# A last value product placed behind the next step's first score product, with VectorE's work of a step reordered and cut in pieces

### What does this kernel compute?

```python
def _L0_xattn_ref(inputs_q, inputs_kv, Wq, Wk, Wv, Wo):
    ...
    q = (inputs_q @ Wq).reshape(b, sq, H, HD) * (1.0 / np.sqrt(HD))
    k = (inputs_kv @ Wk).reshape(b, skv, H, HD)
    v = (inputs_kv @ Wv).reshape(b, skv, H, HD)
    scores = jnp.einsum('bqhd,bkhd->bhqk', q, k)
    attn = jax.nn.softmax(scores, axis=-1)
    ctx = jnp.einsum('bhqk,bkhd->bqhd', attn, v).reshape(b, sq, H * HD)
    return ctx @ Wo
...
x = x + _L0_xattn_ref(_layernorm(x, axis=-1), ctx_2048, L0_xattn_Wq, L0_xattn_Wk, L0_xattn_Wv, L0_xattn_Wo)
x = x + _L0_attn_ref(...)
x = x + _L0_ffn_ref(...)
```

### Which lines change?

TensorE runs the seventh value product of step k - 2, which waits for a sum of VectorE, after the first score product of step k + 1 and no longer at the end of step k. VectorE makes that sum (`value_sum_d`) before the first low part of the probabilities and no longer after it. The low part of a context chunk is made in three pieces at three places, its first at the start of the step; the three operations of a quantizing piece are spread over the step, the last at its end. ScalarE's high part of a chunk moves from early in a step to the end of the step before, and its two alpha operations move behind the high parts of the probabilities. GpSimd's block sums start one step earlier than the chunk's split, when TensorE has finished the second bank of scores (s2), and the loads of a chunk are issued at another place. The waits on `ctx_lo` count three pieces to a chunk (left out below where only that changes).

```diff
...
-            def sum_t(j):
+            def sum_t(j, at=None):
                 pool.wait_ge(in_ctx, 64 * (j + 1))
+                if at is not None:
+                    pool.wait_ge(s2_done, at + 1)
                 for dst, a, b in ((T1, B12, B11), (T2, B22, T1), (T3, B22, B12), (T4, B21, T2)):
...
             for k in range(NS):
-                found = prep_at(k)
-                if found is not None:
-                    sum_t(found)
+                found = prep_at(k + 1)
                 if k:
                     sums(k - 1)
+                if found is not None:
+                    sum_t(found, k)
                 if k == ABS_AT + 2 * WP + 1:
...
                     q_copy(ii)
-                split_hi(k)
                 if 0 <= k - ABS_AT < 2 * WP:
...
                     value_e_u(k - LAG)
-                if visit(k):
-                    for g, h in enumerate(heads_of(k)):
-                        last = nc.scalar.activation(alpha[:, h:h + 1], nmax_of(k, g, 1), ACT.Exp, bias=nmax_of(k, g), scale=-1.0)
-                    last.then_inc(al_done, 1)
                 hi_part(k, V22, 3, 0)
...
                 hi_part(k, S4, 1, 4)
+                if visit(k):
+                    for g, h in enumerate(heads_of(k)):
+                        last = nc.scalar.activation(alpha[:, h:h + 1], nmax_of(k, g, 1), ACT.Exp, bias=nmax_of(k, g), scale=-1.0)
+                    last.then_inc(al_done, 1)
                 if ii < NP:
                     q_hi_part(ii)
+                split_hi(k + 1)
...
-            def split_lo(k):
+            PIECES = ((0, 3), (3, 2), (5, 2))
+            def split_lo(k, n):
                 c = prep_at(k)
...
                     return
+                at, m = PIECES[n][0] * BLK, PIECES[n][1] * BLK
                 v.wait_ge(ctx_hi, c + 1)
-                nc.vector.scalar_tensor_tensor(t_part(c, 1), stage[:, 0:7 * BLK], CTX_SCALE, t_part(c, 0), ALU.mult,
-                                               ALU.subtract).then_inc(ctx_lo, 1)
+                nc.vector.scalar_tensor_tensor(t_part(c, 1)[:, at:at + m], stage[:, at:at + m], CTX_SCALE,
+                                               t_part(c, 0)[:, at:at + m], ALU.mult, ALU.subtract).then_inc(ctx_lo, 1)
...
-            def prob_sums(k):
-                for n, (dst, a, b, op) in enumerate(((S1, V21, V22, ALU.add), (S3, V21, V11, ALU.subtract),
-                                                     (S2, S1, V11, ALU.subtract), (S4, S2, V12, ALU.subtract))):
-                    if n == 0:
-                        v.wait_ge(exp_done[0], k + 1)
-                        if k:
-                            v.wait_ge(lo_done, 5 * k)
-                        else:
-                            v.wait_ge(q_lo, 2)
-                    if n == 1:
-                        v.wait_ge(exp_done[1], k + 1)
-                    if n >= 2:
-                        v.wait_ge(p_sum, 4 * k + n - 1 + (n == 3))
-                    nc.vector.tensor_tensor(prob_part(k, dst), prob_part(k, a), prob_part(k, b), op).then_inc(p_sum, 1)
+            def prob_sum(k, n):
+                dst, a, b, op = ((S1, V21, V22, ALU.add), (S3, V21, V11, ALU.subtract),
+                                 (S2, S1, V11, ALU.subtract), (S4, S2, V12, ALU.subtract))[n]
+                if n == 0:
+                    v.wait_ge(exp_done[0], k + 1)
+                    if k:
+                        v.wait_ge(lo_done, 5 * k)
+                    else:
+                        v.wait_ge(q_lo, 2)
+                if n == 1:
+                    v.wait_ge(exp_done[1], k + 1)
+                if n >= 2:
+                    v.wait_ge(p_sum, 4 * k + n - 1 + (n == 3))
+                nc.vector.tensor_tensor(prob_part(k, dst), prob_part(k, a), prob_part(k, b), op).then_inc(p_sum, 1)
...
-            def quant(n):
+            def quant(k, m):
+                if not 0 <= k - QUANT_AT < 4 * WP or (k - QUANT_AT) % 2:
+                    return
+                n = (k - QUANT_AT) // 2
                 piece = wst[:, (n % 2) * D:(n % 2 + 1) * D]
-                m = n // WP
-                v.wait_ge(in_w[n % 2], 16 * (WP + n // 2 + 1))
-                nc.vector.tensor_scalar(piece, piece, wsc[:, 4 + m:5 + m], MAGIC, ALU.mult, ALU.add).then_inc(w_step, 1)
-                v.wait_ge(w_step, 2 * n + 1)
-                nc.vector.tensor_scalar(piece, piece, -MAGIC, 1.0, ALU.add, ALU.min).then_inc(w_step, 1)
-                v.wait_ge(w_step, 2 * n + 2)
-                if n >= 2:
-                    v.wait_ge(out_w[n % 2], 16 * (n // 2))
-                nc.vector.tensor_scalar(wter[:, (n % 2) * D:(n % 2 + 1) * D], piece, -1.0, None, ALU.max).then_inc(w_quant, 1)
+                if m == 0:
+                    v.wait_ge(in_w[n % 2], 16 * (WP + n // 2 + 1))
+                    nc.vector.tensor_scalar(piece, piece, wsc[:, 4 + n // WP:5 + n // WP], MAGIC, ALU.mult, ALU.add).then_inc(w_step, 1)
+                elif m == 1:
+                    v.wait_ge(w_step, 2 * n + 1)
+                    nc.vector.tensor_scalar(piece, piece, -MAGIC, 1.0, ALU.add, ALU.min).then_inc(w_step, 1)
+                else:
+                    v.wait_ge(w_step, 2 * n + 2)
+                    if n >= 2:
+                        v.wait_ge(out_w[n % 2], 16 * (n // 2))
+                    nc.vector.tensor_scalar(wter[:, (n % 2) * D:(n % 2 + 1) * D], piece, -1.0, None, ALU.max).then_inc(w_quant, 1)
             def step(k):
+                if k:
+                    split_lo(k, 0)
                 v.wait_ge(s2_done, k + 1)
...
                     q_four_sums(k + 2)
-                split_lo(k)
                 if k == ABS_AT + 2 * WP + 1:
...
                     link(nc.vector.reciprocal(wsc[:, 4:6], wsc[:, 6:8]))
-                if 0 <= k - QUANT_AT < 4 * WP and (k - QUANT_AT) % 2 == 0:
-                    quant((k - QUANT_AT) // 2)
-                prob_sums(k)
-                lo_part(k, V22, 3, 1)
+                prob_sum(k, 0)
+                split_lo(k, 1)
+                quant(k, 0)
+                for n in range(1, 4):
+                    prob_sum(k, n)
+                split_lo(k, 2)
+                quant(k, 1)
                 if k >= LAG:
                     value_sum_d(k - LAG)
+                lo_part(k, V22, 3, 1)
                 lo_part(k, S1, 1, 2)
...
                 add_values(k - LAG, 0)
+                quant(k, 2)
...
             q_four_sums(0)
-            split_lo(-1)
+            for n in range(3):
+                split_lo(-1, n)
             q_out(1)
...
                 value_product(k, val_e, S4, B11, False, True).then_inc(v3_done, 1)
+            def last_value(k):
                 pe.wait_ge(vd_done, k + 1)
...
                     pe.wait_ge(exp_done[0], k)
-                pe.wait_ge(ctx_lo, a + w)
+                pe.wait_ge(ctx_lo, 3 * (a + w))
                 ii = k + 2
                 product(k, bank_a(k), A11, B11, True, False).then_inc(s1_done, 1)
+                if k > LAG:
+                    last_value(k - LAG - 1)
                 product(k, bank_e(k), S1, T1, True, False).then_inc(s5_done, 1)
...
+            last_value(NS - 3)
             turn(0)
...
             values(NS - 2)
+            last_value(NS - 2)
             values(NS - 1)
+            last_value(NS - 1)
             for f in range(1, H):
...
```

More of the change, by code:

```diff
@@ L423, in load_ctx @@
                 if c:
-                    sp.wait_ge(ctx_lo, c)
+                    sp.wait_ge(ctx_lo, 3 * c)
                 for n, blk in enumerate((B11, B12, B21, B22)):
@@ L429, in turn_n @@
             def turn_n(c):
-                sp.wait_ge(ctx_lo, c + 1)
+                sp.wait_ge(ctx_lo, 3 * (c + 1))
                 if c >= RING:
@@ L474, in _ @@
                 turn_p(k - 1, 1)
-                for c in range(2, NCH):
-                    if SPLIT_AT[c] == k + 1:
-                        load_ctx(c)
                 for c in range(1, NCH):
@@ L493, in _ @@
                     store_w((k - QUANT_AT - 1) // 2)
+                for c in range(2, NCH):
+                    if SPLIT_AT[c] == k + 2:
+                        load_ctx(c)
             sp.wait_ge(s4_done, NS)
```

### Where does the old version spend its time?

The page is one execution under the profiler, slowest core; times in us unless marked ns, Lnnn a source line. Parts: engine busy times, 40 slices in busy tenths (PEclk is TensorE's granted clock), DMA queues, the critical chain, the costliest instruction groups (busy, mean ns, idle before and its releaser), DMA issues.

```text
span 2173.9 us, 46145 instructions
## 1 busy us (share of the span) xinstructions
PE 1984.7 (91%) x17330; PEld 1594.6 (73%) x17334; DVE 1660.5 (76%) x3346; ACT 1137.6 (52%) x2484; POOL 294.5 (14%) x465
## 2 busy tenths in 40 slices
PE   5789999999999999999999999999999999999786
PEld 4676886876877877877877877877868868777562
DVE  5777787787878788787888787887888787877426
ACT  3555555565655555555555554555555555545312
POOL 1011111211211111111111121111111111200001
PEclk8899999999999999999999999999999999999988
DMA  5567786887877778777787787786876776765650
GB/s 148 133 118 148 152 158 138 155 150 144 160 133 147 130 134 161 135 147 145 130 148 152 128 157 137 132 160 136 146 150 132 138 136 119 141 119 95 212 193 5
DMA packets 966943, 304.43 MB, mean 140 GB/s; under 512 B 893984, under 2 KB 952864, under 8 KB 965824
## 3 DMA queue, kind: packets, MB, share of 16 engines
q1 hardware_dynamic: 966720, 301.47, 70.9%
HBM read 72.16 MB, written 4.46 MB: 35 GB/s over the span
## 4 chain that ended last, share of the span: by engine, by line
PE 63%; DVE 19%; issue 8%; ACT 6%; DMA 2%; ACTq 1%; SPq 0%; POOL 0%; DVEq 0%; POOLq 0%
PE ps_s L1176 23%; PE ps_t L1176 18%; PE ps_w L1191 11%; PE ps_v L1191 7%; DVE bulk L817 4%; ACT pp L631 4%; DVE prob L863 4%; DVE pp L868 3%; DVE ps_w L887 2%; DVE mx L833 1%; DMA bulk<-in_vo 1%; PE ps_w L1150 1%; ACT alpha L676 1%; PE ps_v L1163 1%; PE ps_t L1270 1%
## 5 line engine op out<-in xcount | busy, mean ns | idle before, releaser
L1176 PE MATMUL ps_s<-bulk 128*128 128x128 f16 (+2 forms) x4752 | 589.0, 274 | 2.9 <-DVE bulk L809 2.7
L1191 PE MATMUL ps_v<-nring,pt 128*128 128x256 f16 x4704 | 581.3, 273 | 3.3 <-DVE acc L877 1.5
L1191 PE MATMUL ps_w<-nring,pt 128*128 128x256 f16 x3528 | 456.2, 274 | 119.4 <-DVE ps_w L887 117.6
L868 DVE SCALAR_TENSOR_TENSOR pp<-prob,pp 128x384 f16<-128x384 f32 (+4 forms) x680 | 515.3, 806 | 62.8 <-ACT pp L631 62.7
L1191 PEld LDWEIGHTS ps_v<-nring,pt 128*128 128x128 f16 x4704 | 458.7, 98 | 64.0 <-DVE acc L792 2.9
L1176 PEld LDWEIGHTS ps_s<-bulk 128*128 128x128 f16 x4752 | 408.4, 99 | 117.3 <-DVE bulk L809 2.9
L1191 PEld LDWEIGHTS ps_w<-nring,pt 128*128 128x128 f16 x3528 | 333.9, 98 | 198.1 <-DVE ps_w L887 155.3
L1176 PE MATMUL ps_t<-bulk 128*128 128x384 f16 (+2 forms) x3564 | 453.5, 272 | 13.9 <-ACT ps_t L651 13.4
L1176 PEld LDWEIGHTS ps_t<-bulk 128*128 128x128 f16 x3564 | 302.2, 98 | 105.0 <-ACT ps_t L651 14.6
L631 ACT ACTIVATE pp<-prob 128x384 f16<-128x384 f32 (+4 forms) x680 | 373.2, 621 | 10.8 <-DVE prob L863 9.7
L863 DVE TENSOR_TENSOR prob<-prob 128x384 f32<-128x384 f32 (+2 forms) x544 | 276.0, 540 | 49.8 <-ACT prob L620 44.7
(11 more groups left out here) (187 smaller groups left out, 1379.0 us busy)
## 6 DMA issues: line engine op xcount, KB each, us to landing
stage<-in_ctx SPq DMA_DIRECT2D x196, 128.0 KB, 2.9
wst<-in_w SPq DMA_DIRECT2D x64, 256.0 KB, 3.2
bulk<-in_vo SPq DMA_DIRECT2D x16, 512.0 KB, 6.0
acc<-in_qk SPq DMA_DIRECT2D x11, 512.0 KB, 3.9
pt<-pp SPq DMA_TRANSPOSE x272, 5.6
tern_d<-wter SPq DMA_DIRECT2D x32, 128.0 KB, 3.0
bulk<-tern_d SPq DMA_DIRECT2D x2, 2048.0 KB, 11.1
nring<-in_aw SPq DMA_DIRECT2D x3, 1024.0 KB, 8.0
```

The source lines that it names most:

```text
L868: nc.vector.scalar_tensor_tensor(pp_part(k, 1, blk, n), prob_part(k, blk, n), P_SCALE, pp_part(k, 0, blk, n), ALU.mult, ALU.subtract).then ...
L1176: ins = mm(out if n == 1 else out.rearrange("p (n m) -> p n m", m=P), q_part(e, qlo, a)[:, c * P:(c + 1) * P], t_moving(k, run, tlo, b, c) ...
L1191: ins = mm(dst, pt[:, tile:tile + P], n_part(c, clo, b), start=(first and n == 0 and plo == 0 and clo == 0), stop=(last and n == w - 1 and ...
```

### How long did it take before?

| What | Value |
|---|---|
| Time, median of 3 runs | 2175.51 us (2173.81 to 2178.58) |
| Profiled execution | 2175.8 us, span in the trace 2173.9 us |
| Mean granted TensorE clock, share of full speed | 0.981 |
| TensorE (PE) busy | 1984.7 us (91%) |
| VectorE (DVE) busy | 1660.5 us (76%) |
| ScalarE (ACT) busy | 1137.6 us (52%) |
| GpSimd (POOL) busy | 294.5 us (14%) |
| Chain that ended last | PE 63%, DVE 19%, issue 8%, ACT 6%, DMA 2% |

### Faster or slower?

New time over old: 0.9385, so faster.

The changed kernel takes 2041.16 us (median of four runs, 2039.34 to 2042.59) against 2174.66 us of the kernel before on the same chip. The ratio is 0.9385, with a 95% interval from 0.9366 to 0.9404: 133.5 us less.

The account below looks back on a forecast made before the run. The prediction took TensorE to set the loop's pace, with gaps only before the seventh value product: 2175.5 less 117.6 us of waits, plus 24 us of new waits, gives 2082 us; it predicted 2083 us, range 2058 to 2128 us.

Parts of the forecast that it names:

- the 117.6 us of idle time: TensorE's 134 waits before the seventh value product, 0.88 us each; nearly all 117.6 us should leave the path.
- 14 us for a VectorE that comes late: In 47 steps that split a chunk, VectorE reaches the next step's first maximum late, 0.3 us each, 14 us.
- removes the gap twice over: Sum first, ready near 1006.3; and two products, about 1.96 us, stand between the sum's input and the product needing it.
- 5.7 us of VectorE's work in 5.9 us of TensorE's: From the sum's input to the next first maximum, VectorE's work nearly fills TensorE's six products; 1.51 us idle used up.
- The other 10 us: An allowance of about 10 us for other new waits, beside the 14 us for splitting steps.
- The strongest way to slower: GpSimd's block sums stretch maxima by 1.8 us, VectorE 1 us later in 47 steps: 132 us back, 2190 us; slower 0.05.

### Why was the prediction right in its direction and wrong in its size?

The prediction said 2083 us, with a range from 2058 to 2128 us; measured were 2041.16 us, 133.5 us less than before. The mechanism was right, and two terms of its sum (2175.5 - 117.6 + 24 = 2082 us) were not. It took the 117.6 us of idle time for the whole cost of the gaps, where closing them also took 29.2 us off TensorE's busy time. And it added 14 us for a VectorE that comes late in the steps that split a chunk, where TensorE's waits on the maxima came to 2.1 us.

**The main cause, as predicted: a gap on TensorE is closed.** TensorE makes a step's seventh value product from a sum that VectorE makes. Before, TensorE stood idle before the seventh value product 134 times, 117.6 us in all, until VectorE had made the value sum; after, 5 times and 2.8 us. With the rest of the change in place either move closes it by itself: with the product put back alone the kernel took 2038.94 us, with the sum put back alone 2040.32 us, with both put back 2106.03 us, and TensorE again waited 131 times. The prediction said that the change removes the gap twice over, by the product's place and by the sum's; that was right in the literal sense: one of the two moves is spare.

**The term that was mis-sized: a gap costs more than its idle time.** Products that follow one another overlap: each is counted as 1.15 us and the next starts after 0.98 us, and at a gap that overlap is lost. Two lines of the trace before show one:

```profile
1005.69 1.15 PE L1191 MATMUL ps_v<-nring,pt 128*128 128x256 f16 x9
...
1007.51 1.16 PE L1191 MATMUL ps_w<-nring,pt 128*128 128x256 f16 x9 [0.68 <-DVE ps_w L887]
```

From start to start these are 1.82 us, 0.84 us more than 0.98, and only 0.68 us of it is listed as idle. The profile books the rest as busy time, so it isn't in the waits. TensorE's busy time fell from 1984.7 to 1955.5 us with the same products. It follows the number of gaps more than their length:

| Kernel | Waits for the value sum | Waits on maxima | TensorE busy |
|---|---|---|---|
| before | 134, 117.6 us | none listed | 1984.7 us |
| alphas moved alone | 132, 85.8 us | none listed | 1983.6 us |
| both moves undone | 131, 55.2 us | none listed | 1980.1 us |
| the two moves alone | 8, 5.6 us | 44, 29.8 us | 1964.9 us |
| after | 5, 2.8 us | 4, 2.1 us | 1955.5 us |

The waits halve from row one to row three, and the busy time falls by only 4.6 us. Between the first row and the last are 29.2 us and some 125 gaps (134 less 9), but not all of it is overlap. Added up over the matmuls of the loop, from each start to the next, the kernel after is about 132 us shorter: 104.0 us less idle time, 20.3 us less lost overlap (35 gaps at the full clock in place of 159, whatever they wait for, 0.16 us each), 6.7 us less at the lower clock, and 1.2 us of small differences. The line between idle time and overlap rests on the ends that the profile models; their sum doesn't. The Trainium skill, in "TensorE: Matmul & The Clock Gate", section "Step-by-step: what each phase is for", says that a matmul's drain overlaps the next one's fill, and that a single one cannot hide it. The 1.15 us beside the 0.98 us in these traces agree.

**The clock has a small part.** In the kernel before, the gap is about 2.1 us long in eight steps between 200 and 1900 us, where VectorE both splits a chunk and quantizes. Three of these gaps are followed at once by a fall of the granted clock from 2.4 to 1.2 GHz (0.50). One of them, and the windows view of the time behind it:

```profile
988.02 1.15 PE L1191 MATMUL ps_v<-nring,pt 128*128 128x256 f16 x9
991.28 2.08 PE L1191 MATMUL ps_w<-nring,pt 128*128 128x256 f16 x9 [2.12 <-DVE ps_w L887]
993.16 2.90 PE L1176 MATMUL ps_s<-bulk 128*128 128x384 f16 x12
995.90 1.14 PE L1176 MATMUL ps_t<-bulk 128*128 128x384 f16 x6
...
991.50:994.50 3.00, 3.00 (x14) 1.78 (x13) 2.96 (x7) 0.00 (x0) 0.00 (x0) 0.50 0.00 0
```

From 991.28 to 995.90 are 4.62 us for products that take 2.94 us at 2.4 GHz, so such a fall costs about 1.7 us, and three of them about 5 us. With the alphas alone moved, the eight gaps of 2.1 us stayed and four were followed by a fall. With both moves undone in the changed kernel no gap between 200 and 1700 us was over 0.9 us, and no fall came there. In the kernel after, the granted clock is 1.00 from 131 to 1892 us. The rest of the 6.7 us lies at the loop's start and end.

**The term that did not come: 14 us for 47 splitting steps.** The prediction let VectorE arrive late at the next maximum when it splits a chunk and quantizes. The sum behind it, 5.7 us of VectorE's work in 5.9 us of TensorE's, was right for a plain step: VectorE idles 0.58 us there, where it had idled 1.51 us. In a step with both extras the maximum does start late:

```profile
993.81 1.15 PE L1196 MATMUL ps_s<-bulk 128*128 128x256 f16 x12
...
995.55 0.55 DVE L839 TENSOR_REDUCE mx<-ps_s 128x1 f32<-128x384 f32 x1
...
996.01 0.56 DVE L834 CUSTOM_DVE_ANT_0 ps_t<-ps_t,part_e 128x384 f32<-128x384 f32 x1
```

It starts 1.74 us after the product that it reads, where it is 1.19 us in a plain step. But the 0.43 us that VectorE otherwise waits for the next product take up most of these 0.55 us, and TensorE's waits on the maxima are 2.1 us in the whole run. The other 10 us, for new waits in general, were right in size: all idle time of TensorE but that before the value sum grew by 10.8 us (idle 189.2 us before and 85.2 us after, less the 114.8 us of the value sum). That is in part luck, since none of it lies between 200 and 1800 us. The waits for a ScalarE copy of the scores grew by 6.9 us in the first 200 us, and the 2.1 us before the maxima come after 1800 us. So the sum that holds is 2173.9 - 114.8 - 29.2 + 10.8 = 2040.7 us, the span of the trace.

**The strongest way to slower had the right pair and the wrong operands.** The prediction feared that GpSimd's block sums, once they run beside the maxima on which TensorE waits, would stretch those as they stretch the low parts. The sums do stretch some of VectorE's work: beside them the low parts, which read two operands from SBUF, took 5.35 us instead of 3.22. But the maxima, to which the prediction carried that price, read the scores in PSUM, and kept their 0.56 us beside the sums; of VectorE's work there only the small `nmax` operation, which reads SBUF, went from 0.16 to 0.58 us. The Trainium skill says this of the pair, in "SBUF — State Buffer", section "Who interferes with whom": a VectorE instruction with two SBUF inputs contends with a GpSimd one that reads SBUF, and one with at most one such input, outside some fast modes, does not. The traces agree in both directions. So the sums' move, which the prediction feared, is what the gain needs: with the two moves alone the kernel took 2075.13 us, with 44 new gaps of 29.8 us before the last score product; with GpSimd's sums and their loads moved as well, 2040.85 us.

**What the prediction passed over: ScalarE's alphas.** With these two small operations moved behind ScalarE's high parts, and nothing else changed, the kernel took 2139.67 us against 2176.21 us before, since ScalarE's high part, VectorE's low part and the sum stood in one row behind them. Beside the two moves they add nothing: the kernel without the alphas' move and the pieces, at 2040.85 us, is as fast as the whole change. The pieces were not timed by themselves.

### What carries over to other kernels?

Price a gap between dependent streams of matmuls as its idle time plus the overlap that is lost at the restart, and read that overlap from the trace: the counted time of one product less the distance between two starts (here 0.17 us of 1.15, and 0.16 us a gap over the loop). When a wait on the pace-setting engine closes, look for the engine that now has no slack, and for what stretches its work by running beside it; move the disturber beside work that it doesn't stretch. Where several edits attack one wait, undo them one at a time: here, with the rest in place, either of two would have done, and a third, the alphas' move, gained 36.5 us (2176.21 less 2139.67) without them and nothing beside them.

### What did the runs show of the hardware that had not been expected?

The lost overlap counts as busy time: a kernel whose TensorE was 1.5% less busy (1955.5 for 1984.7 us) did the same products. A gap of 2.1 us could also cost clock: of eight in the loop three were followed at once by 1.2 GHz, and where no gap of that length was left between 200 and 1800 us, as after the change, the granted clock stayed at 2.4 GHz. And the stretching beside GpSimd depends on what VectorE reads: low parts from SBUF went from 552 to 725 ns on average over the run with the moves alone, while a maximum from PSUM took 0.56 us beside the sums and away from them. GpSimd gains as well: its block sums took 1005 ns each on average in the old place, beside the low parts, and 726 ns in the new one, beside the maxima.
